# Second-layer gate weights as signs: eight instead of twelve gate matmuls a group

### What is the reference?

```python
h = jnp.maximum(_layernorm(x, axis=-1), 0.0)
e = jnp.concatenate([h[row], h[col]], axis=-1)              # 128 values for each edge
g1 = _lrelu(jnp.einsum('ef,hgf->heg', e, gate_w1))          # 4 heads x 64
alpha = _lrelu(jnp.einsum('heg,hog->heo', g1, gate_w2))     # 4 heads x 1
a = pos[col][None, :, None] * jnp.exp(alpha)
alpha_n = a * (1.0 / rowsum + 1e-16)[:, row]                # rowsum: sum of a over a row
m1 = _lrelu(jnp.einsum('ef,hgf->heg', e, msg_w1))           # 4 heads x 128
beta = _lrelu(jnp.einsum('heg,hog->heo', m1, msg_w2))       # 4 heads x 64
out = x + jnp.mean(segment_sum(alpha_n * beta), axis=0)
# _lrelu(v) = v if v >= 0 else 0.2 * v
```

### What was edited?

The gate weights of the second layer, `w2t[:, VALS:]`, are replaced by their signs (+1, 0, -1). Their sizes, times 0.8, multiply the rows of `w1` that belong to the gate, before `w1` is transposed, halved into float16 and used; a positive factor passes through the relu. The sizes and the signs are worked out by VectorE between the third and the fourth phase of the sort in a row. As a sign is exact in float16, the matmul with the low half of the second-layer gate weights is left out: two matmuls instead of three, for each of two parts in each of two tiles. The scales of the linear part and of the exponential change with it, and the maximum over the gate weights is left out.

```diff
--- before.py
+++ after.py
@@ -120,13 +120,18 @@
         lin_src = sb("lin_src", [P, VALS + HEADS], F16)
         lin_dst = sb("lin_dst", [P, VALS + HEADS], F16)
         lin_lo = sb("lin_lo", [P, VALS + HEADS], F16)
-        w_top = sb("w_top", [P, 3], F32)
-        w_low = sb("w_low", [P, 3], F32)
-        w_abs = sb("w_abs", [P, 3], F32)
-        w_all = sb("w_all", [P, 3], F32)
-        w_exp = sb("w_exp", [P, 3], I32)
-        w_expf = sb("w_expf", [P, 3], F32)
-        power = sb("power", [P, 7], I32)
+        gate_neg = sb("gate_neg", [P, 2 * HEADS], F32)
+        gate_abs = sb("gate_abs", [P, 2 * HEADS], F32)
+        gate_size = sb("gate_size", [P, 2], F32)
+        gate_plus = sb("gate_plus", [P, 2 * HEADS], F32)
+        gate_minus = sb("gate_minus", [P, 2 * HEADS], F32)
+        w_top = sb("w_top", [P, 2], F32)
+        w_low = sb("w_low", [P, 2], F32)
+        w_abs = sb("w_abs", [P, 2], F32)
+        w_all = sb("w_all", [P, 2], F32)
+        w_exp = sb("w_exp", [P, 2], I32)
+        w_expf = sb("w_expf", [P, 2], F32)
+        power = sb("power", [P, 6], I32)
 
         acc = sb("acc", [P, BUCKETS, VROW], F32)
 
@@ -219,6 +224,7 @@
         s_posn = sem("s_posn")
         s_wt = sem("s_wt")
         s_wmax = sem("s_wmax")
+        s_wrow = sem("s_wrow")
         s_wmaxa = sem("s_wmaxa")
         s_wcopy = sem("s_wcopy")
         s_lin = sem("s_lin")
@@ -563,7 +569,7 @@
                 if not (fixed(g) and g < 2):
                     act.wait_ge(s_wgt, g - 1)
                 act.activation(expa[:, s, :, :], beta[:, s, :, VALS:VALS + HEADS], ACT.Exp,
-                               scale=power[:, 6:7].bitcast(F32)).then_inc(s_expa, 1)
+                               scale=power[:, 5:6].bitcast(F32)).then_inc(s_expa, 1)
 
             def step(g, u):
 
@@ -728,14 +734,31 @@
                 return k
 
             k = KEYS_IN
-            for s in range(1, PHASES_ROW - 1):
+            for s in range(1, 4):
+                k = row_phase(k, s)
+
+
+            dve.wait_ge(s_win, 16 * (N_WIN + HEADS))
+            gates = w2t[:, VALS:]
+            dve.tensor_scalar(gate_plus[:, :], gates, 0.0, None, ALU.is_gt)
+            dve.tensor_scalar(gate_minus[:, :], gates, 0.0, None, ALU.is_lt)
+            link(dve.tensor_scalar(gate_neg[:, :], gates, -1.0, None, ALU.mult))
+            link(dve.tensor_tensor(gate_abs[:, :], gates, gate_neg[:, :], ALU.max))
+            link(dve.tensor_reduce(gate_size[:, :], gate_abs[:, :].rearrange("p (k h) -> p k h", k=2), AX.X, ALU.add))
+            dve.tensor_tensor(gates, gate_plus[:, :], gate_minus[:, :], ALU.subtract)
+            for c in range(2):
+                last = dve.tensor_scalar(w1[:, c, :], w1[:, c, :], gate_size[:, c:c + 1], 1.0 - NEG_SLOPE,
+                                         ALU.mult, ALU.mult)
+            last.then_inc(s_wrow, 1)
+
+            for s in range(4, PHASES_ROW - 1):
                 k = row_phase(k, s)
 
 
             dve.wait_ge(s_wt, 2 + PAIRS)
             link(dve.tensor_copy(w2t[:, 0:VALS], ps_w2))
-            dve.wait_ge(s_win, 16 * (N_WIN + HEADS))
-            weight_sets = (w1[:, :, :].rearrange("p c e -> p (c e)"), w2t[:, 0:VALS], w2t[:, VALS:])
+            dve.wait_ge(s_wrow, 1)
+            weight_sets = (w1[:, :, :].rearrange("p c e -> p (c e)"), w2t[:, 0:VALS])
             for n, w in enumerate(weight_sets):
                 dve.tensor_reduce(w_low[:, n:n + 1], w, AX.X, ALU.min)
                 last = dve.tensor_reduce(w_top[:, n:n + 1], w, AX.X, ALU.max)
@@ -752,10 +775,14 @@
             link(dve.tensor_copy(w_expf[:, :], w_exp[:, :]))
             e1 = w_expf[:, 0:1]
 
+
+
             dve.tensor_scalar(power[:, 0:1], e1, -1.0, 134.0 + 127, ALU.mult, ALU.add)
-            dve.tensor_scalar(power[:, 1:3], w_expf[:, 1:3], -1.0, 128.0 + 127, ALU.mult, ALU.add)
-            link(dve.tensor_scalar(power[:, 5:7], w_expf[:, 1:3], e1, -(134.0 + 128 - 127), ALU.add, ALU.add))
-            link(dve.tensor_scalar(power[:, 3:5], power[:, 5:7], -1.0, 254.0, ALU.mult, ALU.add))
+            dve.tensor_scalar(power[:, 3:4], e1, -1.0, 134.0 + 127, ALU.mult, ALU.add)
+            dve.tensor_scalar(power[:, 1:2], w_expf[:, 1:2], -1.0, 128.0 + 127, ALU.mult, ALU.add)
+            dve.tensor_scalar(power[:, 5:6], e1, 1.0, -(134.0 - 127), ALU.mult, ALU.add)
+            link(dve.tensor_scalar(power[:, 4:5], w_expf[:, 1:2], e1, -(134.0 + 128 - 127), ALU.add, ALU.add))
+            link(dve.tensor_scalar(power[:, 2:3], power[:, 4:5], -1.0, 254.0, ALU.mult, ALU.add))
             link(dve.tensor_scalar(power[:, :], power[:, :], 23, None, ALU.logical_shift_left))
             pw = power[:, :].bitcast(F32)
             for c in range(PAIRS):
@@ -771,8 +798,9 @@
                             count[:, :].unsqueeze(2).to_broadcast([P, BLOCKS, 2])).then_inc(s_count, 1)
 
             dve.wait_ge(s_lin, 1)
-            for n, (a, b) in enumerate(((0, VALS), (VALS, VALS + HEADS))):
-                link(dve.tensor_scalar(lin[:, a:b], ps_b[:, 1, a:b], pw[:, 3 + n:4 + n], NEG_SLOPE, ALU.mult, ALU.mult))
+            for n, (a, b, slope) in enumerate(((0, VALS, NEG_SLOPE),
+                                               (VALS, VALS + HEADS, NEG_SLOPE / (1.0 - NEG_SLOPE)))):
+                link(dve.tensor_scalar(lin[:, a:b], ps_b[:, 1, a:b], pw[:, 2 + n:3 + n], slope, ALU.mult, ALU.mult))
 
             dve.wait_ge(s_total, 1)
             link(dve.tensor_scalar(grp_i[:, :], ps_s_bank[:, 0:BUCKETS], float(GROUP - 1), None, ALU.add))
@@ -791,8 +819,7 @@
             dve.tensor_scalar(iota_group[:, :], iota_group[:, :], end_col[:, 0:1], None, ALU.is_ge).then_inc(s_past, 1)
             link(dve.tensor_copy(lin_hi[:, :], lin[:, :]))
             dve.tensor_tensor(lin_lo[:, :], lin[:, :], lin_hi[:, :], ALU.subtract)
-            for n, (a, b) in enumerate(((0, VALS), (VALS, VALS + 2 * HEADS))):
-                link(dve.tensor_scalar(w2t[:, a:b], w2t[:, a:b], pw[:, 1 + n:2 + n], 1.0 - NEG_SLOPE, ALU.mult, ALU.mult))
+            link(dve.tensor_scalar(w2t[:, 0:VALS], w2t[:, 0:VALS], pw[:, 1:2], 1.0 - NEG_SLOPE, ALU.mult, ALU.mult))
             link(dve.tensor_copy(w2_hi[:, :], w2t[:, :]))
             dve.tensor_tensor(w2_lo[:, :], w2t[:, :], w2_hi[:, :], ALU.subtract).then_inc(s_wcopy, 1)
 
@@ -974,7 +1001,7 @@
             add_up(g, blks[2])
 
             mean = stat[:, 0, 0:1]
-            dve.tensor_scalar(mean, power[:, 5:6].bitcast(F32), 1.0 / HEADS, None, ALU.mult)
+            dve.tensor_scalar(mean, power[:, 4:5].bitcast(F32), 1.0 / HEADS, None, ALU.mult)
 
             dve.wait_ge(s_acc, GROUPS)
             sums = acc[:, 0:BLOCKS, VALS:VALS + HEADS]
@@ -1001,7 +1028,7 @@
             pe.wait_ge(s_const, N_CONST)
             pe.wait_ge(s_xin, 16 * N_XIN)
             pe.transpose(ps_pos, pos_rows[:, :], ident[0:64, 0:64]).then_inc(s_wt, 1)
-            pe.wait_ge(s_win, 16 * (N_WIN + HEADS))
+            pe.wait_ge(s_wrow, 1)
             for c in range(PAIRS):
                 for k in range(2):
                     last = pe.transpose(ps_w[c][:, k, :], w1[:, 2 * c + k, :], ident[:, :])
@@ -1102,8 +1129,10 @@
                 for t in range(TILES):
                     cols = slice(t * P, (t + 1) * P)
                     for k in range(2):
-                        split(ps_b[:, t, VALS:VALS + HEADS], hid_hi[:, s, 0, k, cols], hid_lo[:, s, 0, k, cols],
-                              (w2_hi, w2_lo), VALS + k * HEADS, VALS + (k + 1) * HEADS)
+                        w = w2_hi[:, VALS + k * HEADS:VALS + (k + 1) * HEADS]
+                        for x in (hid_hi, hid_lo):
+                            pe.matmul(ps_b[:, t, VALS:VALS + HEADS], x[:, s, 0, k, cols], w, start=False, stop=False,
+                                      skip_group_check=True)
                 for h in range(HEADS):
                     if h % 2 == 0:
                         pe.wait_ge(s_hid, g * PAIRS + (h // 2 + 2))
```

### What did one profiled run look like?

The page is one execution under the profiler, slowest core; times in us unless marked ns, Lnnn a source line. Parts: engine busy times, 40 slices in busy tenths (PEclk is TensorE's granted clock), DMA queues, the critical chain, the costliest instruction groups (busy, mean ns, idle before and its releaser), DMA issues.

```text
span 4160.7 us, 172249 instructions
## 1 busy us (share of the span) xinstructions
PE 3772.6 (91%) x56059; PEld 3473.0 (83%) x56059; DVE 3873.3 (93%) x8140; ACT 3597.6 (86%) x7926; POOL 2811.5 (68%) x3344
## 2 busy tenths in 40 slices
PE   1221999999999999999999999999999999999995
PEld 1111899999999999999999999999999999999995
DVE  7998899999999999999999999999999999999998
ACT  8432899999999999999999999999999999999994
POOL 0000777777777777777777777777777777777773
PEclk9555999999999999999999999999999999999997
DMA  1030222222222222222222222222222222222232
GB/s 37 0 37 8 43 37 37 37 37 37 38 37 38 37 37 37 37 38 37 37 37 37 37 37 38 37 38 37 37 37 37 38 37 38 37 37 37 37 37 27
DMA packets 324386, 147.42 MB, mean 35 GB/s; under 512 B 187705, under 2 KB 297474, under 8 KB 324354
## 3 DMA queue, kind: packets, MB, share of 16 engines
q0 software_dynamic: 53248, 55.48, 12.4%
q1 hardware_dynamic: 270786, 91.55, 10.4%
q10 hardware_dynamic: 320, 0.00, 0.0%
HBM read 140.92 MB, written 5.33 MB: 35 GB/s over the span
## 4 chain that ended last, share of the span: by engine, by line
PE 90%; DVE 7%; ACT 2%; issue 1%; POOL 0%; DMA 0%; POOLq 0%; DVEq 0%; SPq 0%; ACTq 0%
PE ps_b L1099 13%; PE ps_a L1080 13%; PE ps_a L1082 13%; PE ps_a L1081 13%; PE ps_b L1090 7%; PE ps_b L1089 7%; PE ps_b L1088 7%; PE ps_s L1124 7%; PE ps_s L1125 5%; DVE key L675 3%; PE ps_x L1067 2%; DVE key L676 2%; PE ps_x L1069 2%; PE ps_a L1037 1%; ACT hid_lo L468 1%; ACT place_t L468 1%
## 5 line engine op out<-in xcount | busy, mean ns | idle before, releaser
L420 POOL DMA_INDIRECT rows<-node_d,idx x1664 | 1760.8, 1058 | 402.7 <-issue 296.5
L881 DVE SCALAR_TENSOR_TENSOR hid_lo<-ps_a,hid_hi 128x512 f16<-128x512 f32 x2496 | 1630.5, 683 | 43.7 <-ACT hid_hi L544 22.6
L544 ACT ACTIVATE hid_hi<-ps_a 128x512 f16<-128x512 f32 x2496 | 1390.3, 594 | 22.1 <-PE ps_a L1082 1.4
L1080 PE MATMUL ps_a<-feat,w_src 128*128 128x256 f16 x4992 | 1362.0, 273 | 1.3 <-DVE hid_lo L881 1.3
L1081 PE MATMUL ps_a<-feat,w_dst 128*128 128x256 f16 x4992 | 1361.8, 273 | 0.0
L1082 PE MATMUL ps_a<-feat,w_lo 128*128 128x256 f16 x4992 | 1361.7, 273 | 0.0
L427 POOL TENSOR_TENSOR vals<-beta,vals 128x512 f32<-128x512 f32 x832 | 870.1, 1046 | 502.1 <-DVE vals L899 494.9
L1090 PE MATMUL ps_b<-w_hi,hid_lo 128*128 128x64 f16 (+1 forms) x9984 | 925.3, 183 | 0.0
L1089 PE MATMUL ps_b<-w_lo,hid_hi 128*128 128x64 f16 (+1 forms) x9984 | 922.2, 183 | 0.0
L1088 PE MATMUL ps_b<-w_hi,hid_hi 128*128 128x64 f16 (+1 forms) x9984 | 921.5, 183 | 0.0
L1088 PEld LDWEIGHTS ps_b<-w_hi,hid_hi 128*128 128x128 f16 x9984 | 854.9, 97 | 10.8
(11 more groups left out here) (177 smaller groups left out, 6447.5 us busy)
## 6 DMA issues: line engine op xcount, KB each, us to landing
place_bc<-place_d SPq DMA_DIRECT2D x832, 64.0 KB
rows<-node_d,idx POOLq DMA_INDIRECT x1664
hblk<-hsrc_d SPq DMA_DIRECT2D x832, 32.0 KB
node_d<-node SPq DMA_DIRECT2D x1, 1625.0 KB, 21.8
hsrc_d<-node SPq DMA_DIRECT2D x2, 800.0 KB, 21.3
out_dram<-xc SPq DMA_DIRECT2D x1, 1536.0 KB
splace<-in_src_dram SPq DMA_DIRECT2D x1, 768.0 KB
sdst<-in_dst_dram SPq DMA_DIRECT2D x1, 768.0 KB
```

The source lines that it names most:

```text
L420: pool.indirect_dma_start(out=rows[:, u, t, :], out_offset=None, in_=node_d, in_offset=bass.IndirectOffsetOnAxis(ap=idx[:, u, t:t + 1], ax ...
L544: act.activation(hid_hi[:, s, c, :, :], ps_a[c][:, :, :], ACT.Relu).then_inc(s_hids, 1)
L881: dve.scalar_tensor_tensor(hid_lo[:, s, c, :, :].rearrange("p a g -> p (a g)"), ps_a_flat[c], 0.0, hid_hi[:, s, c, :, :].rearrange("p a g ...
L1080: pe.matmul(o, w1_src[:, 2 * c + k, :], feat[:, f, 0, :], start=True, stop=False)
```

### How long did it take before?

| | before |
|---|---|
| median of 3 runs | 4165.14 us (4163.95 to 4165.93) |
| profiled execution, its own time | 4162.41 us |
| span of its profile | 4160.7 us |
| TensorE matmul busy | 3772.6 us (91%), 56059 instructions |
| TensorE weight load busy | 3473.0 us (83%) |
| VectorE busy | 3873.3 us (93%) |
| ScalarE busy | 3597.6 us (86%) |
| GpSimd busy | 2811.5 us (68%) |
| chain that ended last | TensorE 90%, VectorE 7%, ScalarE 2% |

### What was predicted before the run?

The prediction took TensorE to bound the kernel at 4.44 us a group, with VectorE becoming a second limit. It summed 4165 - 86 (matmuls) + 2 (sort) + 5 (VectorE) = 4086 us, range 4076 to 4112 us.

### Faster or slower?

Faster: a run takes 1.2% less time than it did.

| | before | after |
|---|---|---|
| median | 4165.18 us (4163.95 to 4165.93, 4 runs) | 4115.95 us (4113.6 to 4117.44, 4 runs) |
| span of the profile | 4160.7 us | 4111.8 us |
| TensorE matmul busy | 3772.6 us (91%) | 3717.4 us (90%) |
| TensorE weight load busy | 3473.0 us (83%) | 3300.9 us (80%) |
| GpSimd busy | 2811.5 us (68%) | 2921.8 us (71%) |

The ratio is 0.9882, with a 95% interval of 0.9864 to 0.9899. The kernel is 49 us faster; the prediction was 4086 us with a range up to 4112.

A forecast was written before the change was run, and what follows sets the result against it.

The forecast's parts named there:

- What bounded the kernel before: Group loop, 2000 to 3000 us: TensorE sets the pace, busy all 1000 us, 4.44 us per group of 256 edges.
- What the change removes: Gate matmuls on TensorE: four of twelve dropped in each of 832 groups, about 26 ns each, 86 us in all.
- Whether anything else stops the group from shrinking: Group loop: VectorE busy 4.174 us a group and ScalarE 4.10, against 4.335 us; nearly all of the gain expected.
- the idle time that it took for fixed: VectorE's idle 0.26 us a group: only 0.10, the waits for ScalarE, can surely shrink; 36.5 us of 1000 is mostly issue.
- VectorE as a second limit: VectorE in the group loop: floor of 4.29 to 4.335 us a group, just at TensorE's new period, keeping some 5 us.
- The part that sorts: Edge sorting: about seven more VectorE operations and two scalings of 128 columns, plus 2 us; late weights a few us more.
- The way to end slower: Group loop: VectorE alternating with ScalarE holds TensorE 0.13 us a group, costing 108 us against 86, 4189 us; slower 0.03.

### Why was the prediction wrong: the busy sums left out a ring of waits through GpSimd?

The change brought 49 us where 79 were predicted, 4115.95 us instead of 4086, outside the range of 4076 to 4112. The main cause: once the matmuls were gone, TensorE was no longer what sets the time of a group. A ring of waits over VectorE (weights), GpSimd (their product with beta), ScalarE (`vals_hi`, `feat`, `hid_hi`) and VectorE again (`hid_lo`) takes 4.36 us a lap at the least, 4.38 on average, while TensorE would need 4.34 (4.44 less the 0.103 us of four matmuls). It cost 37 us: with the same work, but the exponential and the weights moved ahead of the evacuations of the hidden layer, which takes those two evacuations out of the ring, the changed kernel took 4078.9 us, with 4.336 us from one group to the next and TensorE again in steady laps.

**What bounded the kernel before: right.** The prediction said TensorE, with 4.44 us a group. TensorE's laps there, 31 of them in a row, took 4.43 and 4.45 us in turn, while those of VectorE ran from 4.34 to 4.93 us, and the same new order in the kernel before gave 4164.6 us against 4164.4, so on average the ring had room.

**What the change removes: right.** It said four matmuls of 26 ns in 832 groups, 86 us. With the exponential and the weights ahead in both kernels, the step from twelve to eight a group is worth 4164.6 - 4078.9 = 85.7 us, 25.8 ns each. The Trainium skill, "TensorE: Matmul & The Clock Gate", section "Back-to-back issue gap", gives in its table of isolated gaps a floor of about 25 ns from one matmul of 1 to 64 columns to the next; the traces agree, with 26 ns for four columns and 29 ns for 64, each with a weight load of its own.

**Whether anything else stops the group from shrinking: this step failed.** The prediction compared the busy time of each engine, plus the idle time that it took for fixed, with the new 4.335 us, and found none that was slower. It left GpSimd out, with 760 us of 1000 busy, and no sum over one engine can show a ring over several. The signs stood in the trace before. ScalarE already waited for GpSimd's product in 48 of some 225 groups, 11.8 us of 1000. And by the starts of the weights on VectorE, between 1500 and 2760 us, 152 of 283 laps took 4.34 to 4.37 us, though the mean was 4.440; in all 152 `vals_hi` started 0.02 to 0.04 us after the product had ended. These were the ring's laps, in between those in which TensorE made the others wait. With the new order in that kernel, and TensorE as slow as before, only 23 laps of that length were left. After the change 233 of 286 laps take 4.35 to 4.37 us, 47 take 4.43 or 4.44 and 6 take 4.85 to 4.94, mean 4.382. So the ring left 4.440 - 4.382 = 0.058 us a group of the 0.103 that the matmuls gave: 832 x 0.058 = 48 us, the measured 49. In the sum, 37 us for the ring belong where 5 us stood for VectorE, and 0.3 us where 2 stood for the sort: 4165 - 86 + 0.3 + 37 = 4116 us.

**VectorE as a second limit: wrong.** The prediction put its floor at 4.29 to 4.335 us a group, because it took the idle time before the operation `pick`, marked as issue, for one that can't shrink. It shrank from 36.5 to 7.0 us of 1000 as soon as VectorE had other waits. With one of its operations outside the ring cut short, VectorE was busy 31 us less of 1000, and the kernel took 4114.3 us, as good as unchanged. And with the new order and four gate matmuls left of twelve, a group took 4.235 us, well below that floor. The 5 us kept back for it belonged to another mechanism and were seven times too few.

**The part that sorts: smaller than predicted.** It said 2 us more. The new operations take 1.2 us, from 26.58 to 27.80 us, but the first feature matmul starts only 0.3 us later, at 412.25 instead of 411.95 us. The weights had landed in time: the first new operation shows no wait.

**The way to end slower.** It named an alternation of VectorE and ScalarE that holds TensorE for 0.13 us a group. A ring did hold TensorE, but through GpSimd, and for 4.382 - 4.337 = 0.045 us, too little to eat the gain. The kind was right, and it deserved a place in the sum and not only in the tail.

Three further runs fix the cause. Four more gate matmuls taken from the changed kernel brought 3 us in its own order (4113.0 us) and 83 us in the new one (3995.8 us): a matmul has its price only while TensorE sets the pace. And with GpSimd's product over half the heads, in the old order, the kernel took 4079.0 us, the same as with the new order: shortening this member of the ring does the same as opening the ring. Two things stay open, as no run tried them. The laps of 4.44 us come every sixth time, once for each pass of the kernel's loop of six groups, with `vals_hi` some 0.08 us later behind the product; that the end of the loop on ScalarE costs this time is likely, but not shown. In the six laps of 4.85 to 4.94 us a gather on GpSimd starts 1.6 us late and the product 0.7 to 0.8 us after the weights, where 0.24 us is usual; why it starts late isn't known.

### What carries over to other kernels?

When an engine with a full schedule loses work, look for the next limit among rings as well as among engines: take an operation that occurs once a group, off the engine that is being relieved, and list the distances from start to start. If many laps of the kernel before already take one and the same shorter time, and in each of them an operation starts as soon as another engine's has ended, that time is probably the floor of a ring, and the gain ends there (here 4.36 us against 4.335). The test is a run that opens the ring: the laps of that length must vanish. In kernels whose engines run fixed orders, part of such a ring is order and not data, and moving a small operation ahead of a large one can open it at no cost (here 37 us).

### What did the runs show of the hardware?

TensorE's matmul busy time said 998 of 1000 us after the change, as if it were still full, while taking four more matmuls a group away changed the time by 3 us. The weight loads showed it: 922.81 us of 1000 while TensorE set the pace, 887.05 after the change, 866.46 with four matmuls fewer still, and 920.97 with the new order. They show it in kind rather than in size: with the same four matmuls a group they fell from 919.37 us with the new order to 866.46 with the old one, by 5.8%, where a group became 3.4% longer (4.235 to 4.380 us). The Trainium skill, "Perfetto Trace Analysis", section "Identifying the Most-Contended Engine", says that matmul busy time is no good measure of how close TensorE is to its roofline, and names the weight loads' share, beside the share of peak FLOPs, in its place. The runs agree that matmul busy time misleads: it fell by 2 us of 1000 where the loads fell by 36.

Idle time marked as issue in front of a VectorE operation, here the load of a block number ahead of `pick`, was not a fixed cost: 25.6 us of 1000 before, 6.9 after. What went with it is how long `beta`, the operation ahead of the load, had been ready. Before, ScalarE's `scaled` ended 0.04 us ahead of the start of `beta`, and `pick` followed `beta` by 0.8 to 0.9 us in 264 of 283 groups; after, `scaled` ended 0.26 us ahead, and `pick` followed by 0.6 to 0.7 us in 240 of 287. That the load ran while `beta` still stood in the queue fits this; no run tested it.

Half the columns of GpSimd's product take more than half of its time: 617 ns for 128x256 and 1046 ns for 128x512. If the rest of it grows in proportion to the columns, about 190 ns don't go with them (2 x 617 - 1046); that is an estimate from these two sizes.
